# Who adds the two halves of the memory: GpSimd during the next step, or VectorE at the end of its own

## The edit

The addition moves from GpSimd's program to VectorE's, to the end of the step, behind the decode where the step has one. The scan no longer waits for the addition of two steps earlier, since both are now in order on VectorE. In place of GpSimd, VectorE itself waits for the product (`r_comb`) ahead of the addition. The type of the tiles stays.

```diff
@@ def memory(u), VectorE
             e.wait_ge(r_bound, u + 1)
-            if u >= 2:
-                e.wait_ge(r_ret, u - 1)
             e.tensor_tensor_scan(m[:].rearrange("p a t -> p (a t)"), mask[:], bnd[:].rearrange("p a t -> p (a t)"),
@@ the loop over the steps, VectorE
             memory(u)
             if u in UNIT_L0 and UNIT_L0[u] + 3 < 32:
                 diff0(UNIT_L0[u] + 3)
+            tp, c, t = unit(u)
+            e.wait_ge(r_comb, u + 1)
+            e.tensor_tensor(ret_t(c, t), mem[u % 2][:, 0, :], mem[u % 2][:, 1, :], op=ALU.add).then_inc(r_ret, 1)
@@ the loop over the steps, GpSimd
         for u in range(NU):
-            tp, c, t = unit(u)
             if u % 2 == 1 and u // 2 + 2 < 16:
                 load_v(u // 2 + 2)
             if u == 12:
                 e.wait_ge(r_xntm, 16)
                 e.dma_start(wor[:].rearrange("p k n -> p (k n)"), wo_in).then_inc(d_wo, 16)
-            e.wait_ge(r_comb, u + 1)
-            e.tensor_tensor(ret_t(c, t), mem[u % 2][:, 0, :], mem[u % 2][:, 1, :], op=ALU.add).then_inc(r_ret, 1)
```

## The computation

```python
xn = layernorm(x)
# attention; its own input is xn
key_phase   = tanh((xn @ Wk + bk) @ Wkp + bkp) * phase_scale
query_phase = tanh((xn @ Wq + bq) @ Wqp + bqp) * phase_scale
value = xn @ Wv + bv
mem_real = cumsum(value * cos(key_phase))     # in chunks of 64 tokens
mem_imag = cumsum(value * sin(key_phase))
retrieved = (mem_real * cos(query_phase) + mem_imag * sin(query_phase)) / sqrt(d)
attn = xn + (layernorm(retrieved) * ln_g + ln_b) @ Wo + bo
# network, w(k) = +1 or -1
h = 2 * relu(s0 * concat(xn, -xn) @ w(k0))
h = 2 * relu(s1 * h @ w(k1))
out = x + attn + s2 * h @ w(k2)
```

## The kernel as it stood

| | before |
|---|---|
| median of 3 runs (lowest) | 1669.21 us (1667.74 us) |
| time of the profiled execution | 1662.47 us |
| its span on the slowest core (core 6) | 1660.9 us |
| span, fastest core | 1641.5 us |
| TensorE busy | 1532.9 us, 92% |
| VectorE busy | 1058.8 us, 64% |
| ScalarE busy | 418.1 us, 25% |
| GpSimd busy | 425.4 us, 26% |
| the addition on GpSimd, 32 times | 45.2 us, mean 1413 ns |
| attention steps on the slowest core, first scan to last addition | 139.9 to 425.5 us |

### Profiler output for the unedited kernel

How to read it: one execution, slowest core, us unless ns; L and a number is a source line. 1 busy time by engine, 2 the same in 40 slices (tenths; PEclk the granted TensorE clock), 3 DMA queues, 4 the chain that set the end, 5 groups by cost and what they waited for, 6 DMA issues and landing times.

```text
span 1660.9 us, 21336 instructions; the slowest of 8 cores (1641.5 to 1660.9 us)
## 1 busy us (share of the span) xinstructions
PE 1532.9 (92%) x7170; PEld 691.1 (42%) x7184; DVE 1058.8 (64%) x1468; ACT 418.1 (25%) x525; POOL 425.4 (26%) x166
## 2 busy tenths in 40 slices
PE   3999789999988999999998499999999999999788
PEld 2444344434433444444443144444344444444233
DVE  5118999999788545655556578336654554555776
ACT  2216677757401111111111000331111111111000
POOL 2000112111011323322332244000332332333363
PEclk8999999999999999999999799999999999999899
DMA  9904114211232111111114465220111111111533
GB/s 217 172 1 134 38 34 83 45 32 64 80 123 77 39 51 39 47 43 46 44 39 121 102 161 138 77 77 26 51 39 51 38 40 50 39 51 31 135 120 121
DMA packets 48969, 121.02 MB, mean 73 GB/s; under 512 B 5344, under 2 KB 21856, under 8 KB 48480
## 3 DMA queue, kind: packets, MB, share of 16 engines
q1 hardware_dynamic: 41664, 96.58, 19.9%
q0 software_dynamic: 4896, 14.69, 5.6%
q10 hardware_dynamic: 2304, 8.39, 1.6%
HBM read 115.45 MB, written 18.87 MB: 81 GB/s over the span
## 4 chain that ended last, share of the span: by engine, by line
PE 69%; DVE 14%; issue 8%; DMA 3%; POOL 2%; ACT 2%; SPq 1%; DVEq 0%; POOLq 0%; ACTq 0%
PE ps L468 49%; PE ps L349 10%; DVE mem L740 3%; PE ps L410 2%; DMA xr<-x_fm 2%; PE ps L446 2%; PE ps L367 2%; PE ps L375 2%; DVE w L700 1%; DVE l_T L876 1%; POOL w_P L1001 1%; POOL w_P L995 1%; DVE bnd L735 1%; DMA raw<-k2t 1%; PE ps L417 1%
## 5 line engine op out<-in xcount | busy, mean ns | idle before, releaser
L468 PE MATMUL ps<-h_sb,w_P 128*128 128x512 f16 x2560 | 577.6, 384 | 25.2 <-POOL w_P L1001 19.1
L468 PE MATMUL ps<-l_T,w_P 128*128 128x512 f16 x1920 | 438.6, 382 | 36.6 <-DVE l_T L873 36.6
L468 PEld LDWEIGHTS ps<-h_sb,w_P 128*128 128x128 fp8e4 x2560 | 252.7, 99 | 337.0 <-issue 43.2
L995 POOL TENSOR_TENSOR w_P<-w_P,w_P 128x2048 fp8e4<-128x2048 fp8e4 x40 | 153.1, 3828 | 823.2 <-PE ps L468 528.4
L468 PEld LDWEIGHTS ps<-l_T,w_P 128*128 128x128 fp8e4 x1920 | 188.5, 98 | 274.6 <-issue 58.3
L1001 POOL TENSOR_TENSOR w_P<-w_P,w_P 128x2048 fp8e4<-128x2048 fp8e4 x40 | 158.7, 3967 | 11.1 <-POOL w_P L995 11.1
L825 DVE TENSOR_TENSOR w_P<-raw,raw 128x512 int32<-128x512 int32 x40 | 27.7, 691 | 176.4 <-PE ps L468 172.1
L624 ACT ACTIVATE h_sb<-sum_u,tcols_sb 128x512 f16<-128x512 f32 x32 | 23.1, 722 | 453.9 <-DVE sum_u L936 453.9
L980 POOL TENSOR_TENSOR ret_sb<-mem 128x512 bf16<-128x512 f32 x32 | 45.2, 1413 | 338.6 <-DVE mem L743 338.6
L349 PE MATMUL ps<-xn_sb,w 128*128 128x512 f16 x512 | 119.8, 391 | 12.6 <-ACT h_sb L474 7.1
L819 DVE TENSOR_SCALAR w_P<-raw 128x512 int32<-128x512 int32 x120 | 116.7, 1001 | 21.3 <-DMA raw<-k2t 21.3
(11 more groups left out here) (114 smaller groups left out, 1412.0 us busy)
## 6 DMA issues: line engine op xcount, KB each, us to landing
raw<-k1t SPq DMA_DIRECT2D x64, 512.0 KB, 3.6
xt<-x_tm SPq DMA_DIRECT2D x16, 512.0 KB, 9.4
k0r<-k0t SPq DMA_DIRECT2D x64, 128.0 KB, 2.3
k0r<-k0b SPq DMA_DIRECT2D x64, 128.0 KB, 2.7
acc_d<-ob SPq DMA_DIRECT2D x8, 1024.0 KB, 4.1
raw<-k2t SPq DMA_DIRECT2D x16, 512.0 KB, 5.0
accb<-acc_d SPq DMA_DIRECT2D x16, 512.0 KB, 8.3
xr<-x_fm SPq DMA_DIRECT2D x16, 512.0 KB, 9.6
```

Source lines behind the costliest of these rows:

```text
L468: mm = e.matmul(ps, lhsT=wp8[prod][:, kc, :], rhs=operand(layer, prod, kc), start=(kc == 0), stop=(kc == 15))
L995: e.tensor_tensor(wp8["P6"][:], wp8["P5"][:], wp8["P1"][:], op=ALU.subtract, saturate=False).then_inc(r_w8["P6"], 1)
```

## Expected

The prediction took VectorE to bound the attention steps: 21.9 - 2 + 1.6 - 6.9 - 1 - 3 = 10.6 us slower, so 1680 us, with 1669 to 1692 holding it 8 times in 10.

## Timing with the edit

Change in run time: -0.68%.

The changed kernel took 1657.25 us (median of 5 runs) against 1669.21 us before: a ratio of 0.9932, with a 95% interval of 0.9915 to 0.9950, that is 8 to 14 us faster. The prediction was 1680 us, slower by 11, with 1669 to 1692 as its range. All ratios here compare executions in which no die shows a lowered clock. Thirteen later executions of the kernel before, timed beside the experiments, had a median of 1666.22 us, which puts the gain at 9 us.

The account below looks back on a forecast made before the run.

Parts of the forecast that it names:

- the size of what comes back: Attention steps: 6.9 us given back on VectorE once GpSimd's addition no longer collides with it.
- VectorE sets the pace of the attention steps: From 140 to 424 us, VectorE was taken as the full engine, busy 47.00 of 50 us in a typical stretch.
- 3 us absorbed: At about 240 to 280 us, where TensorE sets the pace, some 3 us of the added time would not show.
- What the additions add: On VectorE: 32 additions, 21.9 us, perhaps 2 less for overlap, plus 1.6 us waiting for products in 11 steps without decode.
- What GpSimd's addition had cost: VectorE operations stretched in the steps: rounding 2.0 us, reduction 4.1, one stalled scan 0.8.
- Moving it takes no wait off the path: Attention steps: nothing on VectorE waits for GpSimd's addition, so moving it only lengthens the full engine.
- The last addition lands 1 us sooner: The last addition was to end about 1 us sooner, taken off the sum.

## Afterwards

### Why the prediction was wrong

The prediction named the right engine and the right mechanism, that GpSimd's addition holds VectorE's operations (stretches those that run beside it), and came out on the wrong side by one term, the size of what comes back. The main cause of the gain: GpSimd's addition held VectorE up for longer than the same addition takes on VectorE itself. With GpSimd writing a constant in place of the addition, and all else as before, the attention steps shrank by 20.8 us and the kernel to 1645 us; with GpSimd making the additions in the changed kernel as well, the steps grew by 28.2 us and the kernel to 1688 us.

Point by point, for the 9.3 us that the attention steps became shorter:

- **VectorE sets the pace of the attention steps.** Right. In the stretch where the prediction let TensorE set it (240 to 280 us) and had 3 us absorbed, it was wrong: a decode step there went from 8.64 to 8.25 us on core 6, no less than the 0.34 us elsewhere. No absorption is seen there.
- **What the additions add.** Right. 32 additions took 22.0 us of busy time, 32 x 0.60 = 19.2 us from the start of each to the start of the next operation, and in the 11 steps without a decode another 0.19 us each for the product, 2.1 us. The prediction had 21.5 in all; these are 21.3.
- **What GpSimd's addition had cost.** This is the step that failed. The prediction gave back 6.9 us: the rounding (2.0), the reduction (4.1) and one scan (0.8). Those came back as said. But those are held only where a step has no decode. The decode's shift-and-OR, which took 1306 ns in each of the 21 decode steps, was put at nothing without a reason. Its plain length is 426 ns, as the same line showed in the other stages of the same trace. 21 x (1306 - 425) = 18.5 us came back there, and 8 x (612 - 479) = 1.1 us in the scaling of the output weights, which was left out too. The whole give-back is 26.5 us, not 6.9.
- **"Moving it takes no wait off the path."** Wrong by 1.8 to 2.8 us. The scan's wait for the addition of two steps earlier was always met, and no idle time was put down to GpSimd, but taking it out shortened the gap in front of 30 scans from 0.17 to 0.11 us, 1.8 us in all; with this wait alone put back, the attention steps took 2.8 us longer.
- **The last addition lands 1 us sooner.** Right: from the start of the last product to the end of the last addition 3.0 us before, 2.0 after. This counts the last of the 32 additions, 0.8 us, a second time, in the prediction's sum too.

The sum again, with the last addition counted once: 19.2 + 2.1 - 0.8 - 26.5 - 1.8 - 1.0 = -8.8 us, against -9.3 measured. The difference is open; the gap's 1.8 could be up to 2.8, and VectorE's waits for the cosine grew from 0.2 to 1.4 us. With only the failed term put right, the prediction's own sum would have been 10.6 - 18.5 - 1.1 = -9.0 us. That it comes so near is in part luck: the 3 us that were not absorbed stand against the wait and the addition counted twice.

The strongest rival within the mechanism, that the addition could have stayed on GpSimd at a better moment, was tried too: beside the scan it stretched the scan from 2.29 to 3.40 us, and the kernel became 4 to 8 us slower than before.

The Trainium skill ("SBUF — State Buffer", § Who interferes with whom) says that a VectorE instruction with two inputs in SBUF contends with a GpSimd instruction that reads SBUF, "not with one that only writes it". This case agrees on both counts: the decode's shift-and-OR, the reduction and the scan, each with two tensors in SBUF, were stretched by 0.8 to 1.1 us by the addition, and the reduction was not stretched by the constant's write (1.28 us with 0.36 us of the write left).

### What to carry to other kernels

Before an operation is taken from GpSimd to a full VectorE, or the other way, ask what VectorE runs beside it: an operation that GpSimd "does for free" can be paid inside the durations of VectorE's own rows, where no idle time and no wait shows it. Compare each group's mean with the shortest and the median of the same form in another stage; a group that is three times its plain length, as here 1306 against 426 ns, is a reason to look at what GpSimd ran at that moment. And price both places: here the addition cost 0.60 us a decode step on VectorE, and on GpSimd 0.88 beside the decode and 1.11 beside the scan. No other moments were tried.

### What the runs showed of the hardware beyond that

- A held operation's record begins as if nothing were wrong and is only longer: the decode's operation 1.31 us in place of 0.42, the scan 3.40 in place of 2.29. The decode's operation ended 0.28 us after GpSimd's addition, the scan 2.15 us after it, each its plain length less 0.14. So its hold was what was left of the addition when it started, less 0.14 us; for the reduction (0.82 us with 1.02 left) and the rounding (1.02 with 1.21 left) it was 0.2 less.
- GpSimd's addition, which reads, held operations with two tensors to read; its write of a constant into the same place did not. The rounding, with one, was held by both, by 1.02 us and by 0.34.
- A wait that is always met cost 0.06 us in front of each of 30 scans, 1.8 us in all.
